# Order of two indirect fetches in a turn of the light terms of a Givens-rotation kernel

### What does this kernel compute?

```python
def _build_mat(rots, idx_i, idx_j, ndim):
    def step(mat, t):
        i, j, theta = t
        c = jnp.cos(theta)
        s = jnp.sin(theta)
        ri = mat[i]
        rj = mat[j]
        mat = mat.at[i].set(c * ri - s * rj)
        mat = mat.at[j].set(s * ri + c * rj)
        return (mat, None)
    mat0 = jnp.eye(ndim, dtype=rots.dtype)
    mat, _ = jax.lax.scan(step, mat0, (idx_i, idx_j, rots))
    return mat.T
...
x = x + _L0_gnn_ref(_layernorm(x, axis=-1), edge_weight, src, dst)
x = x + _L0_ffn_ref(_layernorm(x, axis=-1)[None], ...)[0]
```

### Which lines change?

In Pool's `light_turn` the two fetches change places: the shifts of the next index are fetched first, the terms second. DVE, ACT and PE are as before.

```diff
             def light_turn(q, k, ahead):
-                if ahead > 2:
-                    gather_terms(q * 2 + n + (k + 3))
                 if ahead > 3:
                     if k == 0:
                         gather_d(q + n + 3)
                     else:
                         gather_later(q + 1)
+                if ahead > 2:
+                    gather_terms(q * 2 + n + (k + 3))
```

### Where does the old version spend its time?

The page is one execution under the profiler, slowest core; times in us unless marked ns, Lnnn a source line. Parts: engine busy times, 40 slices in busy tenths (PEclk is TensorE's granted clock), DMA queues, the critical chain, the costliest instruction groups (busy, mean ns, idle before and its releaser), DMA issues. The chain is left out here.

```text
span 632.1 us, 9192 instructions
## 1 busy us (share of the span) xinstructions
PE 494.1 (78%) x2079; PEld 343.1 (54%) x2079; DVE 428.1 (68%) x1123; ACT 257.1 (41%) x835; POOL 256.2 (41%) x277
## 2 busy tenths in 40 slices
PE   0823601188776777679999999999999997899997
PEld 0412400166665776445565655656556555788886
DVE  6999994677867656567878787787887756122222
ACT  0301600156552333144555545555455554333332
POOL 2000004588566630025555454554545550892000
PEclk9975955589976678688999999999999999899999
DMA  9953310000000000000000000000000000122222
GB/s 265 259 94 107 109 37 17 1 3 0 1 2 1 2 1 1 1 0 1 1 0 0 0 0 0 0 0 0 0 0 0 2 1 2 37 75 74 73 74 71
DMA packets 12281, 20.76 MB, mean 33 GB/s; under 512 B 3980, under 2 KB 10870, under 8 KB 12010
## 3 DMA queue, kind: packets, MB, share of 16 engines
q1 hardware_dynamic: 9428, 20.42, 11.8%
q0 software_dynamic: 2304, 0.10, 0.5%
q10 hardware_dynamic: 528, 0.00, 0.0%
HBM read 9.87 MB, written 10.65 MB: 32 GB/s over the span
## 5 line engine op out<-in xcount | busy, mean ns | idle before, releaser
L1742 PE MATMUL logit_ps<-wxs,normed_t 128*125 128x512 f32 x200 | 91.8, 602 | 3.1 <-ACT normed_t L1701 3.1
L1758 PE MATMUL zt_ps<-weights,normed 125*128 125x512 f32 x200 | 90.0, 593 | 0.0
L1975 PE MATMUL sum_ps<-q_sb,here 128*125 128x256 f32 x400 | 88.3, 384 | 1.7 <-ACT here L1955 1.7
L1975 PEld LDWEIGHTS sum_ps<-q_sb,here 128*125 128x125 f32 x400 | 76.2, 191 | 13.8 <-ACT here L1955 2.1
L1553 POOL TENSOR_TENSOR deviation<-deviation,minus_half 125x4 f32 (+1 forms) x26 | 26.3, 1010 | 114.2 <-DVE deviation L1612 114.2
L1557 POOL TENSOR_TENSOR logits<-logits,top 125x512 f32<-125x512 f32 x50 | 52.2, 1044 | 43.4 <-DVE top L1629 43.4
L1989 DVE TENSOR_TENSOR done<-sum_ps,x_sb 125x256 f32<-125x256 f32 x50 | 21.2, 424 | 70.2 <-DMA out_x<-done 53.2
L1742 PEld LDWEIGHTS logit_ps<-wxs,normed_t 128*125 128x125 f32 x200 | 37.9, 190 | 52.1 <-issue 51.2
L1758 PEld LDWEIGHTS zt_ps<-weights,normed 125*128 125x128 f32 x200 | 36.0, 190 | 35.9 <-issue 35.9
L1684 ACT ACTIVATE logits<-logits 125x512 f32<-125x512 f32 x50 | 31.5, 630 | 57.7 <-POOL logits L1557 57.7
L1720 PE MATMUL rotated_ps<-mat_t,x_t 128*125 128x256 f32 x200 | 51.0, 401 | 3.5 <-DVE deviation L1612 3.5
(11 more groups left out here) (293 smaller groups left out, 936.9 us busy)
## 6 DMA issues: line engine op xcount, KB each, us to landing
out_x<-done SPq DMA_DIRECT2D x50, 125.0 KB
x_sb<-in_x SPq DMA_DIRECT2D x1, 5600.0 KB
term_table<-wt_sb SPq DMA_DIRECT2D x1, 2975.0 KB
d_table<-wt_sb SPq DMA_DIRECT2D x1, 743.8 KB
x_sb<-in_x SPq DMA_DIRECT2D x1, 650.0 KB
raw<-term_table,term_i POOLq DMA_INDIRECT x36, 2.3
wt_sb<-in_L_ffn_W_x SPq DMA_DIRECT2D x1, 512.0 KB
wfx_sb<-in_L_ffn_W_fx SPq DMA_DIRECT2D x1, 512.0 KB
```

Of the source, the lines that this page charges most:

```text
L1742: last = pe.matmul(logit_ps[j][:, :], normed2_t[:, j, k * TP:(k + 1) * TP], wxs[:, k, :], start=(k == 0), stop=(k == K2 - 1))
L1758: last = pe.matmul(zt_ps[k][:, :], normed2[:, m % SLOTS, j, k * P:(k + 1) * P], weights[:, j, :], start=False, stop=True, skip_group_check ...
L1975: last = pe.matmul(sum_ps[j][:, :], here[:, j, k, :], q_sb[:, k, :], start=(k == 0), stop=(k == PAIRS - 1))
```

### How fast was the old version?

| | us |
|---|---|
| median of 3 runs | 629.97 (628.65 to 632.25) |
| the profiled execution, its own time | 633.9 |
| its span | 632.1 |
| PE busy | 494.1 (78%) |
| DVE busy | 428.1 (68%) |
| ACT busy | 257.1 (41%) |
| POOL busy | 256.2 (41%) |

### What was predicted before the run?

The prediction took a loop between Pool and the vector engine, not the matrix engine, to bound light turns. Three turns add 2.03 + 2.03 + 1.5 = 5.6 us to 629.97, giving 635.5 us, range 632.3 to 638.5.

### Faster or slower?

Slower: a run takes 0.72% more time than it did.

| | us |
|---|---|
| median before, 18 runs beside it | 632.25 (628.65 to 634.71) |
| median after, 18 runs | 636.16 (632.94 to 638.55) |
| ratio | 1.0072, 95% interval 1.0055 to 1.0090 |
| the profiled execution after, its own time | 635.93 |
| its span | 634.1 |

The kernel became 0.72% slower, which is 4.6 us (3.5 to 5.7) of 632.25. The two medians alone differ by 3.9 us, a ratio of 1.0062, which lies inside the same interval.

A forecast was written before the change was run, and what follows sets the result against it.

The forecast's parts named there:

- a loop between Pool and the vector engine bounds the turn, with the decoding beside it: Light turns before: Pool's issues, landing, addition of shifts and term_i make 12.83 us a turn; decoding runs during the shifts' fetch.
- early shifts bring nothing: Light turns: shifts fetched first save no time, since the operation using them stands behind the decoding.
- Three full turns, no more: Light turns: from Pool's pattern, three full turns issue both kinds of fetch; these carry the cost, 2.03 + 2.03 + 1.5 us.
- The sum for one turn, 2.03 us more: New light turn: 1.28 start + 10.08 issues + 1.43 landing + 1.73 decoding until addition + 0.34 to term_i = 14.86 us.
- Pool's later start costs 0.30 us a turn: Start of Pool's issues: the first transfer now waits for the cast of the next index, 0.30 us behind term_i.
- The third full turn, 1.5 us more: Last turn issuing both kinds: it feeds a turn without row comparisons between decoding steps, so should cost about 1.5 us.
- what follows starts later by as much: Turns behind the light turns: delayed by the whole 5.6 us, since no engine works ahead of them.
- The way to a time that isn't slower, by a higher granted clock: Long stretch after: matrix engine pauses earn 2% over 300 us, ending near 630 us; no own chance, within 0.5%: 0.18.

### Why was the prediction right?

It said 635.5 us, slower, with a range of 632.3 to 638.5; the median was 636.16 us. That the two lie so close is in part luck: the starting value of 629.97 us, a median of three runs, was 2.3 us below that of eighteen, and the forecast rise of 5.6 us was 1.0 above the measured 4.6. The measured ratio of 1.0072 on 629.97 us gives 634.5 us. Main cause: with the shifts fetched first, the terms land last, and their decoding, which had been done while the shifts were still being fetched, stands in series between that landing and Pool's next start. A turn goes from 12.82 to 14.34 us. The largest term of that is 1.67 us of decoding, three row comparisons between its steps included.

- **That a loop between Pool and the vector engine bounds the turn, with the decoding beside it.** Right, and shown. 1.3 us a turn of useless vector work inside the decoding lengthened three turns by 0.4 us in all with the terms fetched first and by 3.3 us with the shifts fetched first. The vector engine's wait moved from the addition of the shifts (3.29 us) to the start of the decoding (4.28 us).
- **That early shifts bring nothing.** Right. Their last issue ends 5 us earlier (192.75 against 197.70 us), and the operation that uses them comes after the decoding in either order, in the new one without a wait for them.
- **Three full turns, no more.** Right. With the change Pool issues both kinds from 187.98, 202.32 and 216.72 us, and from 230.24 us the terms alone, and three distances grew. With the shifts first in the second of these turns alone, the distances were 12.73, 14.39 and 12.96 us.
- **The sum for one turn, 2.03 us more.** It was put together from Pool's later start, the eight issues, the landing and the decoding. The mechanism was right and the size too large; the trace gives 1.5 us. Taking the four terms one by one: the decoding until the addition can start took 1.67 us (199.06 to 200.73), 1.54 from its first to its last operation and 0.13 behind it, where 1.63 and 0.10, so 1.73, were put; the start of Pool behind `term_i` 1.24 where 1.28 was put; the landing 1.33 where 1.43 was put; and the eight issues 9.75 us (187.98 to 197.73) where 10.08 was put. The last is the step that failed: I took the eight issues for the same in either order. In the old order the fourth transfer of a turn, at 1.29 us in place of the usual 0.94, was held up by a scan of the vector engine; in the new order it starts 0.26 us later against that scan and took 1.03 us. That is 0.26 of the 0.33 us.
- **That Pool's later start costs 0.30 us a turn.** It was 0.26 us, so the size was right. With terms first and only the wait for the cast of the next index added, the kernel was 6.1 us slower (4.5 to 7.6), more than with the change itself. But there the fourth transfer took 1.94 us beside the scans; in the changed kernel it took 1.03 us, and the later start (0.26 us) and the shorter transfer (0.26 us) cancel. The phase against the scans was no part of the forecast; that it fell so well here is luck.
- **The third full turn, 1.5 us more.** Mis-sized too: 13.78 against 12.96 us, so 0.8 us. The decoding, here without comparisons, took 1.13 us and the start came 0.26 us later; against that the eight issues were 0.27 us shorter (9.77 against 10.04) and the landing 0.33 us (1.32 against 1.65). In all 3.9 us were measured in the loop where 5.6 were forecast.
- **That what follows starts later by as much.** Not borne out by the traces. In the two profiled executions the rotation's last copy came 2.8 us later (263.02 against 260.25), not 3.9. The turns behind wait for the matrix engine; one of them took 8.65 us where it had taken 10.31 us. These two are single executions whose spans differ by 2.0 us, while the medians differ by 3.9, so this give-back can't be put down to the change.
- **The way to a time that isn't slower, by a higher granted clock.** The kernel was slower, so it didn't come as a whole. From 187 to 232 us the mean granted clock was 0.66 after against 0.71 before, between the levels of 1.2 and 2.4 GHz; from 232 to 262 us it was 0.83 against 0.78, in the stretch of the shorter turn just named, and whether that is the change's doing two single executions don't tell. From 320 to 500 us it was 1.00 (2.4 GHz) in both, so most of the 300 us in which the 2% were to be gained had nothing to gain. Nor is the lower clock the cause of the long turns: with the terms first and the extra vector work it was 0.66 as well, with turns of 12.83 to 13.08 us.

The other side agrees: with Pool's new order kept, but the row comparisons done and the next index cast ahead of the decoding, the distance of Pool's starts was 12.54 us and the kernel took 0.9970 (0.9949 to 0.9990) of the time of before. One thing stays open: in the changed kernel and in each of six further ones the timed difference lies above what the turns explain, by 0.4 to 2.9 us (0.7 us for the change), and no run shows where.

### What carries over to other kernels?

When two fetches for the same consumer share one issuing engine, and the loop through that engine bounds the time, fetch first what has the longer work behind it, so that this work runs beside the other fetch; the one that lands last should be the one whose use is a single short operation. Write the loop down as a sum from one start of the issuing engine to the next, and ask of each reordering which operation now stands behind the last landing. If the other order is wanted, make the request that it needs (here the cast index) ahead of the long work.

### What did the runs show of the hardware that I had not expected?

An indirect transfer issued by Pool mostly took 0.94 or 0.95 us in the light turns. Where it started inside a scan of 128x512 whose two tensor inputs both lie in SBUF, and that scan had 0.26 us or more to go, it ended 0.75 to 0.77 us after the scan's end: a start at 191.38 in a scan that ends at 191.90 gives an end at 192.67; one at 191.72 with 191.98 gives 192.75; one at 191.66 with 192.86 (the second scan, since the first ends just then) gives 193.61; one at 192.18 with 192.50 gives 193.27. A start at 192.97 with an end of the scan at 193.09 shows no delay: 0.95 us. The time of one transfer thus went from 0.95 to 1.95 us with its phase against the scans, and 0.4 us of useless vector work ahead of the scans took 2.7 us off three turns. Transfers that started inside scans that read one input from PSUM took 0.94 or 0.95 us. Scans are not the only operations with this effect: beside an addition of 512 columns with both inputs in SBUF a transfer took 1.30 us (196.63 to 197.93, 0.81 us past the addition's end at 197.12). These are the readings; what is held inside the chip, no run here shows.

The Trainium skill, in "SBUF — State Buffer", section "SBUF: two separate sides", says that the vector engine and GpSimd share one pair of ports by an exclusive lock held for a whole instruction, and that a vector operation with two SBUF inputs takes it against a GpSimd operation that reads SBUF. By that rule a transfer that starts inside such a scan waits for its end; the trace agrees, with the ends 0.75 to 0.77 us behind the scan's. That the one that comes first holds off the other, as the lock has it, the trace doesn't show for the transfer: the two scans that start at 190.64 us, with a transfer under way from 190.13 to 191.08, took 2.45 us, and the two at 252.49 us in the changed kernel, with none under way, 2.44 us. The same section reports a resumption about 115 ns after the vector operation; 0.75 us is the whole rest of the transfer's record, and the trace doesn't part it.
